# A DLRM tower on one core: Gram products in column halves, twelve look-ups, longer copies

## Chip, cores and metric

The kernel runs on one core of one Trainium2 chip. The metric is device time in microseconds (us), the median of three runs.

## What is computed

For each of 512 samples, 27 ids pick 27 vectors of 128 floats from 27 tables. The products of every pair of a sample's vectors (351 numbers) and 16 dense numbers go through a tower of three layers.

```
e = stack([tbl_f[ids[:, f]] for f in range(27)], axis=1)       # 512 x 27 x 128
z = einsum('bnd,bmd->bnm', e, e)[pairs i < j]                  # 512 x 351
h = concat([z, dense_ctx], axis=1)                             # 512 x 367
h = relu(h @ W_top1 + b_top1); h = relu(h @ W_top2 + b_top2)   # 512, 256 wide
y = h @ W_top3                                                 # 512 x 1
```

## The kernel before

The 512 samples are four tiles of 128. Each engine's order of work is written out by hand; engines wait for each other by semaphores alone.

**Look-ups (up to about 56 us).** Eleven small tables (LOOKED_UP_TABLES, 1000 or 1250 rows) are loaded whole by SP, as 8 or 10 chunks of 125 rows (CHS), into a ring of three. TensorE spreads the table's ids over the partitions (`spread_ids`, L399), ScalarE turns them into `idrel` (L651), and VectorE makes one one-hot matrix a chunk (L582; the last chunk's is ScalarE's, L669). The table is split into a rounded part `hi` (ScalarE, L659) and the rest `lo` (VectorE, L588, two chunks at a time). TensorE multiplies each part with the one-hots (`look_up`, L417 for `hi`, L423 for `lo`), and ScalarE copies the 512 vectors, transposed, to `embT` (`vectors`, L637). One-hots and parts lie in two buffers, so VectorE and ScalarE are at most two look-ups ahead. For the first two tables `hi` and `lo` are awaited in two parts, later in one (`parts`).

**Gathers.** The other sixteen features are gathered row by row by GpSimd (L376), four to a group, four groups a tile. TensorE transposes a group into PSUM (`transposes`, L390) and VectorE (even groups) or ScalarE (odd) copies it to `embT` (`move_vectors`, L546). Six groups are transposed between look-ups (AT_LOOKUP), the rest in the tail.

**Tail.** `embT` holds, for each feature element, tile and sample, 32 places next to each other (27 features and 5 zeroed by L597). A Gram product (L446) takes four neighbouring samples: 122 weight columns against 104 moving ones; of the result only the four 26 x 26 diagonal blocks are used. Eight products are a unit, four units a tile. Three units a tile go into two `gram_ps` buffers, one into `acc` (in the last tile `tr_ps`). VectorE copies samples 0 and 1 of each product to `pairs`, ScalarE samples 2 and 3, in eight copies each a unit (`move_pairs`, L539). `pairs` has seven slots of 128 rows. When a tile is copied, SP moves the rows of the first three slots into free rows of the next three by four DMAs (L346), and then loads a later tile's dense numbers (L325). TensorE then does layer 1 (`h1`, L461: four slots, the first of them needing no moved rows), layer 2 (`h2`, L485) and the output (`y`, L496, with `h2T` as weights and one moving column). The results go to `y_sb` and out in one DMA (L354). STEPS is the order of the tail on TensorE, VectorE and ScalarE alike: the units of tile t, with the transposes of tile t+1 between them, then h1 and h2 of tile t-1. Before the look-ups three warm-up products run on zeros (L504).

Of the kernel before, what the change touches and what calls it, by code (L numbers as in the profile page):

```python
# [33 lines left out]
P = 128  # L34
QUAD = 32
QUADS = P // QUAD
LOOKED_UP_TABLES = [4, 6, 3, 7, 8, 5, 11, 12, 15, 20, 21]
# [39 lines left out]
def build_tower(nc, ids, ids_looked_up, dense_ctx_t, tables, W1, b1, W2, b2, W3, out):  # L77
# [39 lines left out]
    WARM = 3  # L117
# [5 lines left out]
    UNITG = 8  # L123
    UNITS = P // (SG * UNITG)
    WIDTH = SG * (FEATS - 1)
    ROWS = QUAD * (SG - 1) + FEATS - 1

    with ExitStack() as ctx:
# [11 lines left out]
        embT = sb("embT", [P, TILES, P, QUAD])  # L140
# [16 lines left out]
        h2T = sb("h2T", [P, 2, H2C, P])  # L157
        y_sb = sb("y_sb", [P, TILES])
# [8 lines left out]
        gram_ps = pb("gram_ps", [P, 2, UNITG, P])  # L167
# [51 lines left out]
        AT_LOOKUP = {2: ORDER[0], 3: ORDER[1], 5: ORDER[2], 7: ORDER[3], 8: ORDER[4], 9: ORDER[5]}  # L219

        def tr(t, groups):
            return [("transposes", t, g) for g in groups if (t, g) in ORDER[len(AT_LOOKUP):]]

        STEPS = tr(1, [2]) + [("gram", 0, 0)] + tr(1, [3]) + [("gram", 0, n) for n in range(1, UNITS)]
        for t in range(1, TILES - 1):
            STEPS += [("gram", t, 0)] + [("y", t - 2, None)] * (t >= 2) + [("gram", t, 1)] + tr(t + 1, [0])
            STEPS += [("gram", t, 2)] + tr(t + 1, [1]) + [("gram", t, 3), ("h1", t - 1, None)]
            if t + 1 < TILES - 1:
                STEPS += tr(t + 1, [2, 3]) + [("h2", t - 1, None)]
            else:  # L230
                STEPS += tr(t + 1, [2]) + [("h2", t - 1, None)] + tr(t + 1, [3]) + [("y", t - 1, None)]
        t = TILES - 1
        STEPS += [("gram", t, u) for u in range(UNITS)]


        STEPS += [("h1", t - 1, None), ("h1 unmoved slot", t, None), ("h2", t - 1, None), ("h1", t, None),
                  ("y", t - 1, None), ("h2", t, None), ("y", t, None)]
# [30 lines left out]
        SPARE = 2  # L268
        Y_AT = 3 * P + WIDTH

        def unit_buffer(t, n):

            if n == SPARE:
                return 2 if t < LAST else 3
            return (t + (0, 1, None, 0)[n]) % 2

        def unit_ps(t, n):

            if n == SPARE:
                return (acc[:, :, :].rearrange("p b (g c) -> p (b g) c", c=P) if t < LAST  # L280
                        else tr_ps[:, :, :, :].rearrange("p b g c -> p (b g) c"))
            return gram_ps[:, unit_buffer(t, n), :, :]

        def copied_units(t, n):

            for u in reversed(range(UNITS * t + n)):
                if unit_buffer(u // UNITS, u % UNITS) == unit_buffer(t, n):
                    return u + 1
            return 0

        def h1_ps(t, n):
            return acc[:, n // 2, P * (n % 2):P * (n % 2 + 1)] if t < LAST else gram_ps[:, n // 2, 4 * (n % 2), :]
# [14 lines left out]
        def _(sp):  # L307
            def load_table(k):
                f, r = LOOKED_UP[k], k % RING
                if k >= RING:  # L310

                    sp.wait_ge(lo_ready, parts_to(k - RING + 1))
# [68 lines left out]
        def _(pe):  # L381
# [20 lines left out]
            def look_up(k):  # L402
# [16 lines left out]
                for c in range(CHS[k]):  # L419
                    for n, part in enumerate(parts(k)):  # L420
                        if c == part.start:
                            pe.wait_ge(lo_ready, parts_to(k) + n + 1)
                    last = nc.tensor.matmul(acc[:, b, 0:batch], lo[0:ROWS_K, b, c, :], one_hot(k, c),  # L423
                                            start=False, stop=(c == CHS[k] - 1))
                last.then_inc(looked_up, 1)

            def gram(t, n):
# [15 lines left out]
                vectors = embT[:, t, :, :].rearrange("d p f -> d (p f)")  # L443
                for g in range(UNITG):
                    p0 = SG * (UNITG * n + g)
                    last = nc.tensor.matmul(unit_ps(t, n)[0:ROWS, g, 0:WIDTH], vectors[:, QUAD * p0:QUAD * p0 + ROWS],  # L446
                                            embT[:, t, p0:p0 + SG, 1:FEATS], start=True, stop=True)
                last.then_inc(gram_done, 1)

            def h1(t, slots):  # L450

                copied = UNITS * (t + 1) + (SPARE + 1 if t < LAST - 1 else 0)
                pe.wait_ge(pairs_by_dve, copied)
                pe.wait_ge(pairs_by_act, copied)
                pe.wait_ge(w1_loaded, 16)
                for n in range(H1C):
# [10 lines left out]
            def h2(t):  # L467
# [33 lines left out]
            for _ in range(WARM):
                nc.tensor.matmul(tr_ps[:, 1, 0, :], blank[:, :], blank[:, :], start=True, stop=True)  # L504
# [5 lines left out]
            spread_ids(1)  # L510
            for k in range(NK):
# [5 lines left out]
            for kind, t, arg in STEPS:  # L517
# [33 lines left out]
        def _(dve):  # L551
# [20 lines left out]
            for k in range(NK):  # L572
# [11 lines left out]
                for n, c in enumerate(parts(k)):  # L584
# [5 lines left out]
                    last.then_inc(lo_ready, 1)  # L590
# [6 lines left out]
            nc.vector.memset(embT[:, :, :, FEATS:QUAD], 0.0).then_inc(pads_zeroed, 1)  # L597
            for kind, t, arg in STEPS:
# [17 lines left out]
                elif kind == "h2":  # L616

                    dve.wait_ge(h2_done, 2 * t + 2)
                    nc.vector.tensor_scalar(h2T[:, t % 2, 1, :], h2_ps(t, 1), b2_sb[:, 1:2], 0.0,
                                            ALU.add, ALU.max).then_inc(relu2_by_dve, 1)  # L620

            dve.wait_ge(y_done, TILES)
            nc.vector.tensor_copy(y_sb[:, LAST - 1:TILES], gram_ps[:, 0, 0, LAST - 1:TILES]).then_inc(y_copied, 1)

        @block.scalar
        def _(act):
# [116 lines left out]
```

## Time and profile before

| | |
|---|---|
| time, median of 3 runs (lowest to highest) | 117.89 us (117.34 to 118.39) |
| profiled execution: span, first to last instruction | 115.4 us |
| runs less that span | 1.9 to 3.0 us, median 2.45 |
| PE busy (TensorE multiplies) | 108.6 us, 94% |
| PEld busy (TensorE weight loads) | 96.9 us, 84% |
| DVE (VectorE), ACT (ScalarE), POOL (GpSimd) busy | 83.7, 76.4, 67.8 us |

The profile is one execution. Its own time outside the span isn't shown, so the timed runs stand for it. Multiplies are pipelined, and a float32 product appears as two pairs of load and multiply; the distance between starts says more than the busy time. An `x16` in a timeline row is sixteen instructions merged; the time is from the first's start to the last's end. In brackets stands how long the engine was idle before the row, and what it waited for.

### The profile page before, as it was taken

To read this page: it belongs to the slowest core of one execution; us is meant where nothing else is said; L and a number is where in the kernel's file an instruction comes from. 1 tells how busy PE (TensorE), PEld (TensorE's weight loads), DVE (VectorE), ACT (ScalarE), POOL (GpSimd) and SP (SyncE) were. 2 spreads that over 40 slices of the span, in tenths; PEclk is the share of its full clock that TensorE was granted. 3 is DMA by queue.
4 is the path that set the end of the run, shared out by engine and by line. 5 is a ranking of instruction groups with operands and counts; after the bars stand their busy time and mean duration, and the time that the engine had idled before them with its cause. 6 is when DMAs were issued, how large, how long until landed. Compare 5 with 4: busy or idle time off the path is not lost.

```text
span 115.4 us, 2207 instructions
## 1 busy us (share of the span) xinstructions
PE 108.6 (94%) x729; PEld 96.9 (84%) x729; DVE 83.7 (73%) x287; ACT 76.4 (66%) x208; POOL 67.8 (59%) x72
## 2 busy tenths in 40 slices
PE   5599999999989999999799999999999989999991
PEld 4377886888768888887699899999999989999891
DVE  4699699996999996998858989542895416962121
ACT  5456997789958989984369977822778127971210
POOL 2777777777777777787777777776776000000000
PEclk9999999999999999999999999999999999999999
DMA  2898774886548769930221222221221100001000
GB/s 62 252 290 214 165 204 83 230 216 155 129 124 173 196 162 298 351 101 23 77 45 45 71 62 58 64 71 50 60 60 45 40 9 3 0 0 21 0 6 1
DMA packets 5661, 12.16 MB, mean 105 GB/s; under 512 B 2251, under 2 KB 2987, under 8 KB 5522
## 3 DMA queue, kind: packets, MB, share of 16 engines
q1 hardware_dynamic: 3580, 7.80, 25.0%
q0 software_dynamic: 2048, 4.20, 14.5%
q8 instruction: 6, 0.10, 0.4%
q14 instruction: 5, 0.04, 0.1%
q10 hardware_dynamic: 22, 0.02, 0.1%
HBM read 11.77 MB, written 0.00 MB: 102 GB/s over the span
## 4 chain that ended last, share of the span: by engine, by line
PE 70%; DVE 13%; DMA 6%; ACT 5%; issue 2%; SPq 2%
PE gram_ps L446 15%; PE acc L423 14%; PE acc L461 10%; PE acc L417 10%; DMA table<-in_tbl 6%; DVE onehot L582 5%; PE tr_ps L390 5%; PE acc L485 5%; DVE pairs L539 4%; PE gram_ps L461 3%; PE acc L446 3%; DVE lo L588 3%; ACT embT L637 2%; PE tr_ps L485 2%; PE tr_ps L446 1%
## 5 line engine op out<-in xcount | busy, mean ns | idle before, releaser
L376 POOL DMA_INDIRECT emb<-in_tbl,ids_sb x64 | 67.0, 1047 | 20.5 <-issue 19.2
L582 DVE TENSOR_SCALAR onehot<-idrel 125x512 fp32r<-125x512 f32 x81 | 29.1, 429 | 2.9 <-ACT idrel L651 2.8
L417 PE MATMUL acc<-onehot,hi 125*128 125x512 f32 x92 | 25.1, 419 | 1.0 <-DVE onehot L582 1.0
L539 DVE COPY pairs<-gram_ps 26x48 f32<-26x48 f32 (+1 forms) x96 | 19.5, 204 | 8.4 <-PE gram_ps L446 7.1
L539 ACT COPY pairs<-gram_ps 26x48 f32<-26x48 f32 (+1 forms) x96 | 18.7, 194 | 8.5 <-PE gram_ps L446 7.4
L423 PE MATMUL acc<-onehot,lo 125*128 125x512 f32 x92 | 23.4, 397 | 0.6 <-DVE lo L588 0.6
L446 PE MATMUL gram_ps<-embT 128*122 128x104 f32 x192 | 22.3, 270 | 1.2 <-ACT embT L637 0.7
L446 PEld LDWEIGHTS gram_ps<-embT 128*122 128x122 f32 x192 | 21.3, 187 | 1.7 <-ACT embT L637 0.9
L417 PEld LDWEIGHTS acc<-onehot,hi 125*128 125x128 f32 x92 | 17.7, 199 | 5.4 <-ACT hi L659 2.1
L423 PEld LDWEIGHTS acc<-onehot,lo 125*128 125x128 f32 x92 | 17.4, 191 | 5.4 <-DVE lo L588 1.8
L637 ACT COPY embT<-acc 128x512 f32<-128x512 f32 (+2 forms) x12 | 12.3, 1041 | 6.8 <-PE acc L423 6.8
L588 DVE TENSOR_TENSOR lo<-table,hi 125x256 fp32r<-125x256 f32 x46 | 16.3, 412 | 0.0
L659 ACT CAST hi<-table 125x1024 fp32r<-125x1024 f32 (+2 forms) x13 | 12.3, 949 | 3.7 <-DMA table<-in_tbl 3.7
L461 PE MATMUL acc<-pairs,w_sb 128*128 128x128 f32 x96 | 11.4, 277 | 0.0
L461 PEld LDWEIGHTS acc<-pairs,w_sb 128*128 128x128 f32 x96 | 10.9, 192 | 0.2
L390 PE MATMUL tr_ps<-ident,emb 128*128 128x128 f32 x64 | 9.4, 272 | 0.0
L390 PEld LDWEIGHTS tr_ps<-ident,emb 128*128 128x128 f32 x64 | 7.7, 142 | 0.9
L666 ACT ACTIVATE near<-idrel,chunk 125x512 f32<-125x512 f32 x11 | 8.0, 730 | 0.0
L669 ACT ACTIVATE onehot<-near 125x512 fp32r<-125x512 f32 x11 | 7.0, 633 | 0.3
L546 ACT COPY embT<-tr_ps 128x512 f32<-128x512 f32 x8 | 4.9, 610 | 3.0 <-PE tr_ps L390 2.9
L651 ACT ACTIVATE idrel<-gram_ps,base_f 125x512 f32<-125x512 f32 x10 | 6.8, 682 | 0.0
L614 DVE TENSOR_SCALAR h1T<-acc,b_sb 128x128 f32<-128x128 f32 x6 | 1.8, 347 | 5.9 <-PE acc L461 5.9
(51 smaller groups left out, 84.2 us busy)
## 6 DMA issues: line engine op xcount, KB each, us to landing
table<-in_tbl SPq DMA_DIRECT2D x8, 480.0 KB
table<-in_tbl SPq DMA_DIRECT2D x2, 600.0 KB
emb<-in_tbl,ids_sb POOLq DMA_INDIRECT x64, 3.5
w_sb<-in_W SPq DMA_DIRECT2D x1, 1024.0 KB
w_sb<-in_W SPq DMA_DIRECT2D x1, 512.0 KB, 8.9
table<-in_tbl SPq DMA_DIRECT2D x2, 240.0 KB
pairs<-pairs SPq DMA_DIRECT2D x16, 15.0 KB
table<-in_tbl SPq DMA_DIRECT2D x8, 20.0 KB
```

The lines of the kernel that those rows point to most:

```text
L376: pool.indirect_dma_start(emb[:, t % EMB_RING, gathered_features.index(f), :], None, tables[f], bass.IndirectOffsetOnAxis(ids_sb[:, t, f:f ...
L390: last = nc.tensor.transpose(tr_ps[:, n % 2, k, :], emb[:, t % EMB_RING, first + k, :], ident[:, :])
L417: nc.tensor.matmul(acc[:, b, 0:batch], hi[0:ROWS_K, b, c, :], one_hot(k, c), start=(c == 0), stop=False)
L423: last = nc.tensor.matmul(acc[:, b, 0:batch], lo[0:ROWS_K, b, c, :], one_hot(k, c), start=False, stop=(c == CHS[k] - 1))
L446: last = nc.tensor.matmul(unit_ps(t, n)[0:ROWS, g, 0:WIDTH], vectors[:, QUAD * p0:QUAD * p0 + ROWS], embT[:, t, p0:p0 + SG, 1:FEATS], star ...
L461: last = nc.tensor.matmul(h1_ps(t, n), w1_sb[:, a, P * n:P * (n + 1)], pairs[:, t % 2, a + MOVED_SLOTS, :], start=(a == UNMOVED), stop=(a ...
L485: last = nc.tensor.matmul(h2_ps(t, m), w2_sb[:, c, P * m:P * (m + 1)], h1T[:, t % 2, c, :], start=(c == 0), stop=(c == H1C - 1))
L539: last = copy(pairs[QUAD * q:QUAD * q + FEATS - 1, t % 2, a:SLOTS, c0:c0 + UNITG], src.rearrange("r g a -> r a g"))
L582: nc.vector.tensor_scalar(one_hot(k, c), idrel[0:ROWS_K, b, 0:batch], float(c), None, ALU.is_equal).then_inc(onehot_by_dve, 1)
L588: last = nc.vector.tensor_tensor(lo[0:ROWS_K, b, two, :], table[0:ROWS_K, r, two, :], hi[0:ROWS_K, b, two, :], ALU.subtract)
L637: nc.scalar.copy(embT[:, tiles, :, LOOKED_UP[k]], src[:, tiles, :]).then_inc(vectors_out, 1)
L659: nc.scalar.copy(hi[0:ROWS_K, b, c, :], table[0:ROWS_K, r, c, :]).then_inc(hi_ready, 1)
```

## The change

- A Gram product takes two samples: 58 weight columns against 52 moving ones. Two products, one on PSUM partitions 0 to 57, one on 64 to 121, lie at the same columns. Sixteen such pairs are a unit, two units a tile, each with its own `gram_ps` buffer; the units in `acc` and `tr_ps` are gone.
- `embT` lies feature by feature in half tiles: the 64 samples of a half side by side, then the next feature. A product's columns are 64 floats apart; the copies into `embT` write 64 neighbours.
- `move_pairs` has half as many copies, each of 16 products and not 8.
- Twelve tables are looked up; fifteen features are gathered. Eight groups, all of tiles 0 and 1, are transposed between look-ups.
- TensorE awaits `lo` two chunks at a time for every table.
- STEPS is a new list. h1 of tiles 1 and 2 waits for the relu of the h2 before.
- The output layer has W3's single column as weights and `h2T` moving. The first three tiles' outputs are computed together before h1 of tile 3 and stored by a DMA of their own.
- One more warm-up product before the ids, three after the first two spreads.
- The host lays ids and dense numbers by the new sample order.

```
-LOOKED_UP_TABLES = [4, 6, 3, 7, 8, 5, 11, 12, 15, 20, 21]
+LOOKED_UP_TABLES = [4, 6, 3, 7, 8, 5, 11, 12, 9, 15, 20, 21]
-    WARM = 3
+    WARM = 4
+    WARM_AGAIN = 3
-    UNITG = 8
+    HALF = SG // 2
+    UNITG = 16
-    WIDTH = SG * (FEATS - 1)
-    ROWS = QUAD * (SG - 1) + FEATS - 1
+    WIDTH = HALF * (FEATS - 1)
+    ROWS = QUAD * (HALF - 1) + FEATS - 1
-        embT = sb("embT", [P, TILES, P, QUAD])
+        embT = sb("embT", [P, TILES, HALF, QUAD, P // HALF])
-        gram_ps = pb("gram_ps", [P, 2, UNITG, P])
+        gram_ps = pb("gram_ps", [P, 2, UNITG, P // 2])
-        AT_LOOKUP = {2: ORDER[0], 3: ORDER[1], 5: ORDER[2], 7: ORDER[3], 8: ORDER[4], 9: ORDER[5]}
+        AT_LOOKUP = {2: ORDER[0], 3: ORDER[1], 5: ORDER[2], 6: ORDER[3], 7: ORDER[4], 8: ORDER[5], 10: ORDER[6],
+                     11: ORDER[7]}
+        STEPS = [("gram", 0, 0), ("gram", 0, 1), ("transposes", 2, 0), ("gram", 1, 0), ("gram", 1, 1),
+                 ("transposes", 2, 1), ("h1", 0, None), ("transposes", 2, 2), ("h2", 0, None), ("transposes", 2, 3),
+                 ("h1", 1, None), ("gram", 2, 0), ("transposes", 3, 0), ("gram", 2, 1), ("h2", 1, None),
+                 ("transposes", 3, 1), ("transposes", 3, 2), ("h1", 2, None), ("transposes", 3, 3),
+                 ("gram", 3, 0), ("gram", 3, 1), ("h2", 2, None), ("h1 unmoved slot", 3, None), ("y", 2, None),
+                 ("h1", 3, None), ("h2", 3, None), ("y", 3, None)]
...
 def look_up(k):
                 for c in range(CHS[k]):
-                    for n, part in enumerate(parts(k)):
-                        if c == part.start:
-                            pe.wait_ge(lo_ready, parts_to(k) + n + 1)
+                    if c % 2 == 0:
+                        pe.wait_ge(lo_ready, pieces_to(k) + c // 2 + 1)
...
 def gram(t, n):
                 for g in range(UNITG):
-                    p0 = SG * (UNITG * n + g)
-                    last = nc.tensor.matmul(unit_ps(t, n)[0:ROWS, g, 0:WIDTH], vectors[:, QUAD * p0:QUAD * p0 + ROWS],
-                                            embT[:, t, p0:p0 + SG, 1:FEATS], start=True, stop=True)
+                    for h in range(2):
+                        p0 = QUAD * h + UNITG * n + g
+                        last = nc.tensor.matmul(unit_ps(t, n)[P // 2 * h:P // 2 * h + ROWS, g, 0:WIDTH],
+                                                vectors[:, 0:ROWS, p0], embT[:, t, :, 1:FEATS, p0],
+                                                start=True, stop=True)
 def h1(t, slots):
+                if 0 < t < LAST:
+                    pe.wait_ge(relu2_by_act, t)
+                    pe.wait_ge(relu2_by_dve, t)
 def y(tiles):
+                for m in range(H2C):
+                    pe.wait_ge((relu2_by_act, relu2_by_dve)[m], tiles[-1] + 1)
+                    for t in tiles:
+                        last = nc.tensor.matmul(y_ps(t), w3_sb[:, m:m + 1], h2T[:, t, m, :],
+                                                start=(m == 0), stop=(m == H2C - 1))
...
             spread_ids(0)
             spread_ids(1)
+            warm_up(WARM_AGAIN)
...
 def move_pairs(copy, t, n, s):
-                col = (FEATS - 1) * s + QUADS * a + q - 2
+                col = (FEATS - 1) * (s % HALF) + QUADS * a + q - 2
 def move_vectors(copy, t, g):
-                last = copy(embT[:, t, :, f:f + n],
-                            tr_ps[:, tr_index(t, g) % 2, k:k + n, :].rearrange("d f p -> d p f"))
+                last = copy(embT[:, t, :, f:f + n, :].rearrange("d s f p -> d f s p"),
+                            tr_ps[:, tr_index(t, g) % 2, k:k + n, :].rearrange("d f (s p) -> d f s p", s=HALF))
 def vectors(k):
-                    nc.scalar.copy(embT[:, tiles, :, LOOKED_UP[k]], src[:, tiles, :]).then_inc(vectors_out, 1)
+                    nc.scalar.copy(embT[:, tiles, :, LOOKED_UP[k], :], src[:, tiles, :, :]).then_inc(vectors_out, 1)
...
-            nc.vector.memset(embT[:, :, :, FEATS:QUAD], 0.0).then_inc(pads_zeroed, 1)
+            nc.vector.memset(embT[:, :, :, FEATS:QUAD, :], 0.0).then_inc(pads_zeroed, 1)
```

## Rows read from the trace of the kernel before

**Rows 1.** Stretches: us, then busy us of PE, PEld, DVE, ACT, POOL; clock, DMA share, GB/s.

```profile
33.00:56.00 23.00, 23.00 (x109) 18.61 (x107) 21.59 (x59) 18.07 (x26) 18.35 (x16) 1.00 0.64 180
...
93.00:107.00 14.00, 13.67 (x127) 13.61 (x124) 7.30 (x35) 7.80 (x36) 0.00 (x0) 1.00 0.03 6
...
113.50:115.40 1.90, 0.00 (x0) 0.00 (x0) 0.07 (x1) 0.00 (x0) 0.00 (x0) 0.96 0.04 1
```

**Rows 2.** Timeline of weight loads in the tail: start us, us from first to last end.

```profile
80.15 0.53 PEld L496 LDWEIGHTS acc<-w_sb,h2T 128*128 128x128 f32 x4
...
93.92 3.49 PEld L446 LDWEIGHTS gram_ps<-embT 128*122 128x122 f32 x32 [0.39 <-issue]
...
100.74 3.65 PEld L461 LDWEIGHTS acc<-pairs,w_sb 128*128 128x128 f32 x32
```

**Rows 3.** Timeline of VectorE: copies into pairs in tile 3.

```profile
95.97 3.48 DVE L539 COPY pairs<-gram_ps 26x48 f32<-26x48 f32 x16 [2.79 <-PE gram_ps L446]
```

**Rows 4.** Groups by line and shape: busy us, mean ns; copies into pairs.

```profile
L539 DVE COPY pairs<-gram_ps 26x48 f32<-26x48 f32 x48 | 9.5, 198 | 7.7 <-PE gram_ps L446 7.1
...
L539 DVE COPY pairs<-gram_ps 26x56 f32<-26x56 f32 x48 | 10.0, 209 | 0.7
```

**Rows 5.** Timeline of SP's issues: tile 1's row moves, and what waited for them.

```profile
74.18 3.01 SPq L346 DMA_DIRECT2D pairs<-pairs  x4
...
78.46 0.65 SPq L325 DMA_DIRECT2D pairs<-in_ctx_t  x2
```

**Rows 6.** Timeline in tile 3: last copies into pairs, then h1's weight loads.

```profile
101.24 1.72 DVE L539 COPY pairs<-gram_ps 26x48 f32<-26x48 f32 x8
...
107.36 2.75 PEld L461 LDWEIGHTS gram_ps<-pairs,w_sb 128*128 128x128 f32 x24 [0.29 <-issue]
```

**Rows 7.** Timeline of TensorE: two look-ups, the last one, the first Gram products.

```profile
29.47 2.54 PE L417 MATMUL acc<-onehot,hi 125*128 125x512 f32 x10
...
34.74 0.39 PE L399 MATMUL gram_ps<-id_rows_r,pick 128*128 128x512 f32 x1
...
49.75 1.98 PE L423 MATMUL acc<-onehot,lo 125*128 125x512 f32 x8
...
53.45 2.14 PE L423 MATMUL acc<-onehot,lo 125*128 125x512 f32 x8
...
56.72 1.92 PE L446 MATMUL gram_ps<-embT 128*122 128x104 f32 x16 [0.69 <-ACT embT L637]
```

**Rows 8.** Timeline of VectorE in the look-ups.

```profile
13.36 3.22 DVE L582 TENSOR_SCALAR onehot<-idrel 125x512 fp32r<-125x512 f32 x9 [0.93 <-ACT idrel L651]
...
18.17 2.54 DVE L582 TENSOR_SCALAR onehot<-idrel 125x512 fp32r<-125x512 f32 x7
...
36.01 0.68 DVE L546 COPY embT<-tr_ps 128x512 f32<-128x512 f32 x1
...
36.61 2.60 DVE L582 TENSOR_SCALAR onehot<-idrel 125x512 fp32r<-125x512 f32 x7
...
40.47 2.53 DVE L582 TENSOR_SCALAR onehot<-idrel 125x512 fp32r<-125x512 f32 x7
...
53.40 0.27 DVE L595 MEMSET pairs<- 128x256 f32 x1
...
54.42 2.19 DVE L597 MEMSET embT<- 128x2560 f32 x1 [0.48 <-issue]
```

**Rows 9.** Timeline of ScalarE around look-up 1's copies.

```profile
11.78 1.09 ACT L637 COPY embT<-acc 128x512 f32<-128x512 f32 x1
...
12.65 0.68 ACT L651 ACTIVATE idrel<-gram_ps,base_f 125x512 f32<-125x512 f32 x1
...
13.21 1.26 ACT L659 CAST hi<-table 125x1280 fp32r<-125x1280 f32 x1
```

**Rows 10.** Timeline of weight loads: the warm-up products at the start.

```profile
1.05 1.36 PEld L504 LDWEIGHTS tr_ps<-blank 128*128 128x128 f32 x6 [1.05 <-DVE blank L557]
```

**Rows 11.** Timeline of VectorE: the last copy.

```profile
113.41 0.16 DVE L623 COPY y_sb<-gram_ps 128x2 f32<-128x2 f32 x1 [0.47 <-PE gram_ps L496]
```

More of the change, by code:

```diff
@@ L218, in build_tower @@
         ORDER = [(t, g) for t in range(TILES) for g in range(NFG)]
-        AT_LOOKUP = {2: ORDER[0], 3: ORDER[1], 5: ORDER[2], 7: ORDER[3], 8: ORDER[4], 9: ORDER[5]}
[L221 to L237, printed above, removed]
+        AT_LOOKUP = {2: ORDER[0], 3: ORDER[1], 5: ORDER[2], 6: ORDER[3], 7: ORDER[4], 8: ORDER[5], 10: ORDER[6],
+                     11: ORDER[7]}
+        assert TILES == 4 and len(AT_LOOKUP) == 2 * NFG
+        STEPS = [("gram", 0, 0), ("gram", 0, 1), ("transposes", 2, 0), ("gram", 1, 0), ("gram", 1, 1),
[4 more added lines that the diff above has]
+                 ("h1", 3, None), ("h2", 3, None), ("y", 3, None)]
         MOVES = QUADS
@@ L246, in parts_to, with pieces_to @@
             return k + min(k, EARLY)
+        def pieces_to(k):
+            return sum(CHS[:k]) // 2
         def one_hot(k, c):
@@ L267, in build_tower @@
         LAST = TILES - 1
[L268 to L275, printed above, removed]
         def unit_ps(t, n):
[L279 to L282, printed above, removed]
+            return gram_ps[:, n, :, :]
         def copied_units(t, n):
[L286 to L289, printed above, removed]
+            return max(UNITS * (t - 1) + n + 1, 0)
         def h1_ps(t, n):
-            return acc[:, n // 2, P * (n % 2):P * (n % 2 + 1)] if t < LAST else gram_ps[:, n // 2, 4 * (n % 2), :]
+            return (acc[:, n // 2, P * (n % 2):P * (n % 2 + 1)] if t < LAST
+                    else gram_ps[:, n // 2, 8 * (n % 2):8 * (n % 2) + 2, :]
+                    .rearrange("p g c -> p (g c)"))
         def h2_ps(t, m):
@@ L351, in _ @@
                     load_context(t + 2)
+            rows = out.rearrange("(t p) o -> t (p o)", t=TILES)
+            sp.wait_ge(y_copied, 1)
+            sp.dma_start(rows[0:LAST, :], y_sb[0:QUAD * (LAST - 1) + 1:QUAD, 0, :]).then_inc(stored, 16)
             sp.wait_ge(y_copied, 2)
-            sp.dma_start(out.rearrange("(p t) o -> p (t o)", t=TILES), y_sb[:, :]).then_inc(stored, 16)
-            sp.wait_ge(stored, 16)
+            sp.dma_start(rows[LAST:TILES, :], y_sb[0:1, 1, :]).then_inc(stored, 16)
+            sp.wait_ge(stored, 16 * 2)
         @block.gpsimd
@@ L431, in gram @@
                     pe.wait_ge(pads_zeroed, 1)
-                if t == 0 and n == SPARE:
+                if t == 1 and n == 0:
                     pe.wait_ge(vectors_out, NK + 1)
@@ L487, in h2, with y, warm_up @@
                     last.then_inc(h2_done, 1)
-            def y(t):
-                if t == LAST - 1:
-                    pe.wait_ge(relu1_by_act, 2 * TILES)
+            def y(tiles):
                 for m in range(H2C):
-                    pe.wait_ge((relu2_by_act, relu2_by_dve)[m], t + 1)
-                    last = nc.tensor.matmul(y_ps(t), h2T[:, t % 2, m, :], w3_sb[:, m:m + 1],
-                                            start=(m == 0), stop=(m == H2C - 1))
+                    pe.wait_ge((relu2_by_act, relu2_by_dve)[m], tiles[-1] + 1)
+                    for t in tiles:
+                        last = nc.tensor.matmul(y_ps(t), w3_sb[:, m:m + 1], h2T[:, t, m, :],
+                                                start=(m == 0), stop=(m == H2C - 1))
                 last.then_inc(y_done, 1)
+            def warm_up(n):
+                for _ in range(n):
+                    nc.tensor.matmul(tr_ps[:, 1, 0, :], blank[:, :], blank[:, :], start=True, stop=True)
             pe.wait_ge(blank_ready, 1)
-            for _ in range(WARM):
-                nc.tensor.matmul(tr_ps[:, 1, 0, :], blank[:, :], blank[:, :], start=True, stop=True)
+            warm_up(WARM)
             pe.wait_ge(ident_ready, 1)
@@ L528, in _ @@
                 elif kind == "y":
-                    y(t)
+                    y(range(LAST) if t < LAST else [t])
         def move_pairs(copy, t, n, s):
@@ L712 @@
     tiles = ids.shape[0] // P
-    by_group = ids.reshape(QUADS, P // QUADS, tiles, -1).transpose(1, 0, 2, 3).reshape(P, tiles, -1)
+    by_group = ids.reshape(tiles, 2, 2, P // QUADS, -1).transpose(2, 1, 3, 0, 4).reshape(P, tiles, -1)
     places = [(PLACES[i], PLACES[j]) for j in range(len(PLACES)) for i in range(j)]
```

40 lines of the change are left out of this document (19 added, 21 removed).

## The prediction

> **What bounds the kernel now.** I read the busy shares first, then the stretches, then the tail's timeline engine by engine. TensorE has by far the largest. In the tail, behind the look-ups, it and its weight loads fill 13.7 of the 14 us from 93 to 107, VectorE and ScalarE 7.3 and 7.8 [rows 1]. So the tail is TensorE work, laid so that the other waits are covered. The look-up stretch 33 to 56 us is bound twice over: TensorE 23.0 of 23 us, VectorE 21.6.
>
> What sets TensorE's pace in the tail stands in the weight loads [rows 2]. A float32 product is two records of load and multiply. From start to start: L461 (3.65-0.19)/31 = 112 ns, with 128 weight columns and 128 moving; the Gram L446 (3.49-0.19)/31 = 106.5 ns, with 122 and 104; the output layer L496 (0.53-0.19)/3 = 113 ns, with 128 weight columns and one moving. The moving columns don't count; the weight columns do, at 0.87 ns each.
>
> **The Gram products.** Now 128 products of 122 weight columns make 256 records x 106.5 ns = 27.3 us. After, 256 products of 58 columns make 512 records. If the two halves of a pair load one after the other, a record is 58 x 0.87 = 51 ns, 53 with the small fixed part that the two slopes leave, and the sum is 27.3 us again: nothing is gained. If both halves load at once, 27 ns and 13.7 us. No row shows loads into two column halves. Ends: 27 ns; and 106.5 ns, the row as it is with twice the records. The reads are also spread: neighbouring columns, now side by side in memory, will lie 64 floats apart. I take 30 ns, near the lower end, because the halves write different partitions and share no weight column; a unit of 64 records is then G = 1.92 us (now four units of 1.7 us a tile, after two of G).
>
> The Trainium skill's TensorEngine Tiling (Array Packing), Key Properties, says that tiles work independently and can run loads and multiplies in parallel. By that G is 1.7 to 1.9; no run here shows it. Against the change speaks its Advanced Engine Details and Errata, SBUF Cachelines: accesses that each fall on another 16-byte line are penalised; by that G would be longer, as in a rival below.
>
> **The copies into `pairs`.** Now VectorE does 16 in 3.48 us, 0.217 us apart [rows 3]. Its two forms, of 48 and 56 elements, differ by 11 ns [rows 4], so 1.4 ns an element. After, they have 96 and 112: 52 more on average put a copy at 0.217 to 0.29 us, the ends (length costs nothing; 1.4 ns each). Being nearest to the row of the two forms I take 0.275, eight of them 2.2 us a unit; ScalarE has as many and is a little quicker. VectorE's total falls from 128 x 0.217 = 27.8 to 64 x 0.275 = 17.6 us, but it was not the bound; what counts is that two of these batches, 4.4 us, now stand between a tile's first unit and its row moves.
>
> **The row moves**, unchanged, get less cover. SP issues four DMAs in 3.0 us, and the waiter goes on 1.3 us after the last [rows 5]: 74.18 to 78.46 us. In tile 3 VectorE's last copy ends at 102.96, and the weight loads of h1 go on at 107.36 [rows 6]. So 4.4 us from a tile's last copy to its h1. Now h1 of a tile waits behind four Gram units of the next. After, between the second unit of tile 2 and its h1 stand one h2 (1.8 us) and two transposes (0.9), and between the second unit of tile 3 and the rest of its h1 an h2, 8 records of h1 and the joint output products, some 3.4 us.
>
> **The start of the tail, T0.** The twelfth look-up has 10 chunks: TensorE 20 records x 0.227 [rows 7] + a spread of 0.23 = 4.8 us. Two groups of transposes come into the look-ups, 0.7 net with one vector less in each tile. The stall at each of the two 10-chunk tables goes: such a table takes 5.27 us (29.47 to 34.74) where 20 records are 4.53 and the switch from the transposes 0.1, so 0.6 each, since the low parts are now awaited in pairs and the first pair is ready while the high parts still run. 55.6 + 4.8 + 0.7 - 1.2 = 59.9, and ScalarE brings the last vectors 0.3 later. VectorE, alone: its one-hots of look-up 2 wait for ScalarE's idrel [rows 8], which comes after L637; that copy writes 4 bytes every 128 and issues in 0.87 us, against L651's 0.56 for as many elements [rows 9]. Side by side it should cost the latter (ends: 0.56 and 0.87): start at 13.36 - 0.31 = 13.05. From there a table of 10 chunks takes 4.81 us (13.36 to 18.17) and one of 8 3.86 (36.61 to 40.47): 3 x 4.81 + 7 x 3.86 + four vector moves of 0.6 (36.01 to 36.61) = 43.8, to 56.9; then the memsets, 53.40 to 56.61 now, 3.2 us. VectorE is through at 60.1, and the first Gram product waits for its last memset, as now at 56.72 [rows 7]. Both engines give T0 = 60.2.
>
> **Costed at nothing.** The added warm-up products run while TensorE waits for the first ids and the first table; should they lift the clock earlier, the first two look-ups shorten, but VectorE's start at 13.05 hangs on the second table's landing and on ScalarE, so T0 stays. Without that cover they cost at most their own 8 records x 0.21 = 1.7 us [rows 10]. The gathers are 60, not 64, so the last come earlier. In SP's queue one more table load stands ahead of W1, which by VectorE's schedule is then issued over 20 us before the first h1 waits for it. The three early tiles' output products (12 records, nothing to 0.11 us each) and their store lie inside the wait for tile 3's rows.
>
> **The sum.** From T0, the chain: G + 0.35 (a unit's last record to its first copy, as from 93.92 + 16 x 0.1065 to 95.97 [rows 2, 3]) + 4.4 (two units' copies) + 4.4 (rows) + 9.9 (h1(0) 30 x 0.112 = 3.35, transposes 0.45 and 0.35 at 0.11 a record, h2 16 x 0.112 = 1.8, the new wait for its relu 0.35, h1(1) 3.6) + G + 0.35 + 5.0 (copies 2.2, a vector move 0.6, copies 2.2) + 4.4 (rows) + 4.6 (h1(2) 3.35, transposes 0.35, ScalarE's move with its signals 0.9) + G + 0.35 + 4.4 + 4.4 (rows) + 7.6 (24 records of h1(3) 2.7, h2 1.8, relu and y 1.1, copy and store 2.0, as now from 113.41 to the end [rows 11]). That is 3G + 50.1 = 55.9. Span 60.2 + 55.9 = 116.1, against 115.4. The timed median 117.89 is 2.45 above the profiled span: **118.5 us**. TensorE is given about 14 us and then stands before tiles 0, 2 and 3 about as long.
>
> **Rivals.**
> *Loads in turn (slower).* The records stay at 53 ns. Then TensorE binds the units: 8G + 37.5 from T0 (eight units in line; h1, h2 and transposes between them 11.4; from tile 2's last unit to tile 3's first 0.35 + 2.2 + 4.4 + 3.35 + 1.25; behind the last 0.35 + 2.2 + 4.4 + 7.6), equal to the chain at G = 2.5, a record of 39 ns. With 3.41: 60.2 + 64.8 + 2.45 = 127.4. For it: weight columns alone set the pace in every row. Against it: a load runs beside the multiply before it already.
> *Spread reads (slower).* The halves overlap but each read costs what ScalarE's spread write costs, 0.87/0.56 = 1.6 times: 48 ns, G = 3.1, 124.8; with loads in turn too, 96 ns would give 149. The one row with such a stride is a write [rows 9]. The Trainium skill's SBUF Cachelines rule, named above, gives this case; that row agrees with it.
> *The clock falls (slower).* TensorE stands 4 to 5 us before h1(2) and some 3 before h1(3). The clock reads 0.96 over the last 1.9 us, in which TensorE ran nothing [rows 1], so it fell within that. At the lower level a 128-column record takes (1.36-0.33)/5 = 0.21 us [rows 10]: 30 records cost 3.0 us more, the 24 of tile 3 2.4. About 121.5.
> *VectorE cheaper (faster).* A copy's price is its issue: 1.73 us a unit whatever its length. The chain loses 0.75 + 0.9 + 0.75: 116.1. For it: nearly all of a copy's 0.2 us is there whatever its form; against it: the 11 ns between the forms.
>
> **How the numbers follow.** Chances: forecast 0.40, loads in turn 0.19, spread reads 0.10, clock 0.11, VectorE cheaper 0.20. About 1% (1.2 us) is what a measurement here can tell. The forecast's own range, 115.5 to 121 (T0 by 0.7, copies by 1, G from 27 to 40 ns), gives 0.09 faster, 0.22 same, 0.09 slower; the last rival 0.16 faster and 0.04 same; the others are slower. So faster 0.25, same 0.26, slower 0.49. The range 115.0 to 127.5 leaves out the upper half of the loads in turn, the worst of the spread reads and a few hundredths below.
>
> **What would show it.** Gram records 27 to 39 ns apart: the chain binds; over 39: TensorE. First Gram product near 60.2, with a VectorE memset ending just before. Copies 0.27 to 0.29 apart. TensorE idle 4 to 5 us before h1 of tile 2, with SP's four row DMAs inside, and a granted clock below 1 behind it if the third rival holds. It is wrong if the rows' 4.4 us don't show as idle TensorE, or if the tail from T0 is under 53 us.

## The result, and the profile after

The changed kernel takes 135.88 us (median of 4 runs, 135.01 to 136.72) where the kernel before takes 117.88 (117.34 to 118.39): a ratio of 1.153, 95% interval 1.147 to 1.159. The forecast was 118.5, the range 115.0 to 127.5. The profiled span is 133.2 us against 115.4. A few executions of a kernel come out over 1.5% above its fastest; the ratios leave them out, the medians and ranges don't.

First the costliest groups after: line, engine, operation, tile and shapes, count | busy us, mean ns of one | idle us before.

```profile
L434 PE MATMUL gram_ps<-embT 128*58 128x52 f32 x512 | 33.1, 313 | 1.9 <-ACT embT L627 1.2
L434 PEld LDWEIGHTS gram_ps<-embT 128*58 128x58 f32 x512 | 32.4, 227 | 2.9 <-ACT embT L627 1.6
L529 DVE COPY pairs<-gram_ps 26x96 f32<-26x96 f32 (+1 forms) x64 | 16.5, 258 | 22.3 <-PE gram_ps L434 21.6
```

The Gram products were to shrink from 27.3 us to 15.4 (512 records of 30 ns); their loads alone now take 32.4. The timelines say where: weight loads from the first Gram product, VectorE's two neighbours of that moment, and the end of tiles 2 and 3.

```profile
60.18 8.11 PEld L434 LDWEIGHTS gram_ps<-embT 128*58 128x58 f32 x128 [1.64 <-ACT embT L627]
...
99.53 0.30 PEld L453 LDWEIGHTS acc<-pairs,w_sb 128*128 128x128 f32 x2
103.45 3.42 PEld L453 LDWEIGHTS acc<-pairs,w_sb 128*128 128x128 f32 x30 [3.62 <-DMA pairs<-pairs]
106.79 0.36 PEld L378 LDWEIGHTS tr_ps<-ident,emb 128*128 128x128 f32 x3
107.97 8.10 PEld L434 LDWEIGHTS gram_ps<-embT 128*58 128x58 f32 x128 [0.82 <-issue]
...
122.86 5.19 PEld L453 LDWEIGHTS gram_ps<-pairs,w_sb 128*128 128x128 f32 x24 [2.98 <-issue]
```

```profile
57.92 2.19 DVE L587 MEMSET embT<- 128x2560 f32 x1 [0.48 <-issue]
64.49 2.16 DVE L529 COPY pairs<-gram_ps 26x96 f32<-26x96 f32 x8 [4.38 <-PE gram_ps L434]
...
96.87 2.16 DVE L529 COPY pairs<-gram_ps 26x96 f32<-26x96 f32 x8 [1.80 <-PE gram_ps L434]
...
116.26 2.16 DVE L529 COPY pairs<-gram_ps 26x96 f32<-26x96 f32 x8 [1.76 <-PE gram_ps L434]
```

The first row holds two units, 128 records, in 8.11 us. Less the last load's own 0.227 us, a Gram record comes every (8.11-0.227)/127 = 62 ns. The record of [rows 2] took 106.5 ns but had twice the samples, so for the same samples it is 124 against 106.5. The stretches (length, busy us of PE, PEld, DVE, ACT, POOL; then the granted clock) show TensorE full until the first row move that it waits for, and the clock after the last:

```profile
60.00:78.00 18.00, 17.79 (x268) 17.49 (x269) 7.74 (x29) 6.46 (x28) 13.59 (x15) 1.00 0.21 57
78.00:100.00 22.00, 21.79 (x243) 20.88 (x242) 8.93 (x31) 8.52 (x30) 3.44 (x4) 1.00 0.07 20
100.00:116.00 16.00, 11.96 (x162) 11.73 (x161) 3.09 (x11) 3.01 (x11) 0.00 (x0) 1.00 0.02 5
116.30:123.00 6.70, 3.72 (x37) 3.12 (x37) 2.38 (x9) 2.50 (x10) 0.00 (x0) 0.94 0.05 9
122.90:128.40 5.50, 5.50 (x26) 5.50 (x27) 0.37 (x2) 0.74 (x2) 0.00 (x0) 0.50 0.02 3
```

The span is 17.8 us longer: 3.5 of it before the first Gram product (60.2 against 56.7 [rows 7], as forecast), 14.3 behind it.

### The profile page after: what moved, and what is told of

The parts are those of the page before. It is cut to its first block, busy times and chain, and to the rows that moved or that the text cites. A ratio compares the mean times of both kernels' runs of the same rounds, so it can differ in the third digit from the quotient of the medians.

```text
span 133.2 us, 2656 instructions
## 1 busy us (share of the span) xinstructions
PE 121.3 (91%) x1010; PEld 108.0 (81%) x1010; DVE 79.9 (60%) x237; ACT 65.5 (49%) x149; POOL 62.2 (47%) x68
## 3 DMA queue, kind: packets, MB, share of 16 engines
HBM read 12.15 MB, written 0.00 MB: 91 GB/s over the span
## 4 chain that ended last, share of the span: by engine, by line
PE 76%; DMA 10%; DVE 4%; SPq 3%; issue 3%; POOL 2%; ACT 0%
PE gram_ps L434 25%; PE acc L405 15%; PE acc L410 15%; PE acc L453 8%; DMA emb<-in_tbl,ids_sb 5%; PE tr_ps L378 5%; PE gram_ps L453 4%; SPq L331 3%; DVE pairs L529 3%; DMA pairs<-pairs 3%; PE acc L473 3%; POOL emb L364 2%; DMA ids_sb<-in_ids 2%; PE gram_ps L387 1%; DVE h2T L609 1%
## 5 line engine op out<-in xcount | busy, mean ns | idle before, releaser
L364 POOL DMA_INDIRECT emb<-in_tbl,ids_sb x60 | 61.3, 1022 | 19.4 <-issue 18.0
L434 PE MATMUL gram_ps<-embT 128*58 128x52 f32 x512 | 33.1, 313 | 1.9 <-ACT embT L627 1.2
L434 PEld LDWEIGHTS gram_ps<-embT 128*58 128x58 f32 x512 | 32.4, 227 | 2.9 <-ACT embT L627 1.6
L572 DVE TENSOR_SCALAR onehot<-idrel 125x512 fp32r<-125x512 f32 x90 | 32.8, 433 | 0.5 <-ACT idrel L641 0.4
L529 DVE COPY pairs<-gram_ps 26x96 f32<-26x96 f32 (+1 forms) x64 | 16.5, 258 | 22.3 <-PE gram_ps L434 21.6
L529 ACT COPY pairs<-gram_ps 26x96 f32<-26x96 f32 (+1 forms) x64 | 15.3, 238 | 26.7 <-PE gram_ps L434 26.0
L405 PE MATMUL acc<-onehot,hi 125*128 125x512 f32 x102 | 26.7, 404 | 0.3 <-ACT hi L649 0.3
L410 PE MATMUL acc<-onehot,lo 125*128 125x512 f32 x102 | 25.1, 389 | 0.0
L627 ACT COPY embT<-acc 128x512 f32<-128x512 f32 (+2 forms) x13 | 7.1, 551 | 11.1 <-PE acc L410 11.1
L604 DVE TENSOR_SCALAR h1T<-acc,b_sb 128x128 f32<-128x128 f32 x6 | 1.8, 346 | 12.9 <-PE acc L453 12.9
L453 PE MATMUL gram_ps<-pairs,w_sb 128*128 128x128 f32 x32 | 6.6, 392 | 3.0 <-DMA pairs<-pairs 2.7
L453 PEld LDWEIGHTS gram_ps<-pairs,w_sb 128*128 128x128 f32 x32 | 6.2, 296 | 3.4 <-issue 3.0
```

Source lines behind the costliest of these rows:

```text
L364: pool.indirect_dma_start(emb[:, t % EMB_RING, gathered_features.index(f), :], None, tables[f], bass.IndirectOffsetOnAxis(ids_sb[:, t, f:f ...
L405: nc.tensor.matmul(acc[:, b, 0:batch], hi[0:ROWS_K, b, c, :], one_hot(k, c), start=(c == 0), stop=False)
L434: last = nc.tensor.matmul(unit_ps(t, n)[P // 2 * h:P // 2 * h + ROWS, g, 0:WIDTH], vectors[:, 0:ROWS, p0], embT[:, t, :, 1:FEATS, p0], sta ...
L453: last = nc.tensor.matmul(h1_ps(t, n), w1_sb[:, a, P * n:P * (n + 1)], pairs[:, t % 2, a + MOVED_SLOTS, :], start=(a == UNMOVED), stop=(a ...
L529: last = copy(pairs[QUAD * q:QUAD * q + FEATS - 1, t % 2, a:SLOTS, c0:c0 + UNITG], src.rearrange("r g a -> r a g"))
L572: nc.vector.tensor_scalar(one_hot(k, c), idrel[0:ROWS_K, b, 0:batch], float(c), None, ALU.is_equal).then_inc(onehot_by_dve, 1)
```

## The experiments

Two theories at the start: the records cost 62 ns because neighbouring columns lie 64 floats apart (spread reads), or because the two column halves hinder each other (halves in turn). In the first three and the fifth to seventh experiments the products read other columns of `embT` than the reference's, so that memory steps can be set freely; the number of products and all else stay. In the cuts, `flat` is a tile's vectors as one row of floats. The timeline rows are weight loads. The first eight experiments are single runs.

**Both operands side by side.**

```
-  vectors[:, 0:ROWS, p0], embT[:, t, :, 1:FEATS, p0],
+  flat[:, 64 * p0:64 * p0 + ROWS], flat[:, 64 * p0:64 * p0 + WIDTH],
```

> Changed kernel, but each Gram product reads its 58 weight columns and its 52 moving columns from neighbouring floats of embT (wrong vectors, same counts, same PSUM places). Theory S (columns 64 floats apart are what makes a record dear; the halves overlap): a pair of half records, now 125 ns from start to start, falls to 53 to 60 ns, a unit from 4.0 to 1.7 to 1.95 us, and the chain of the forecast binds: span 115 to 118. Theory H (the column-half form itself is dear, since no load hides behind a multiply in it): the pair stays at 110 to 125 ns, the unit at 3.6 to 4.0, the span at 131 to 134.

Measured: 120.4 us (before, beside it, 117.19), span 118.6.

```profile
59.62 3.52 PEld L435 LDWEIGHTS gram_ps<-embT 128*58 128x58 f32 x128 [1.54 <-ACT embT L628]
...
70.49 3.42 PEld L454 LDWEIGHTS acc<-pairs,w_sb 128*128 128x128 f32 x30 [1.96 <-DMA pairs<-pairs]
...
77.80 3.42 PEld L454 LDWEIGHTS acc<-pairs,w_sb 128*128 128x128 f32 x30 [0.67 <-DMA pairs<-pairs]
...
92.73 4.90 PEld L454 LDWEIGHTS acc<-pairs,w_sb 128*128 128x128 f32 x30 [3.62 <-DMA pairs<-pairs]
...
109.56 4.34 PEld L454 LDWEIGHTS gram_ps<-pairs,w_sb 128*128 128x128 f32 x24 [2.98 <-issue]
```

A record takes (3.52-0.133)/127 = 26.7 ns: the lower end that the prediction named. So the halves do overlap, and the reads make the difference to the changed kernel. Of the 14.6 us between the two spans 0.6 lies ahead of the first Gram product, where the kernels are alike; the 14.0 behind it are the reads'. The Gram loads are 32.4 - 14.2 = 18.2 us shorter, so some 4 us of that came back as waits which the long products had covered, 1.96 and 0.67 before the first layers of tiles 0 and 1 among them. This kernel is the one that the prediction's chain described, with 55.9 us from the first Gram product to the end. Here that is 118.6 - 59.6 = 59.0 us, and 3.1 of it is the half clock in two first layers: the 4.90 us of tile 2 where 3.42 is the price at full clock, and the 4.34 of tile 3 where the eighth experiment has 2.76. Without them it is the forecast's 55.9.

```profile
92.50:95.90 3.40, 3.17 (x15) 3.17 (x16) 0.00 (x0) 0.00 (x0) 0.00 (x0) 0.51 0.00 0
...
109.50:112.90 3.40, 3.31 (x15) 3.34 (x16) 0.00 (x0) 0.74 (x2) 0.00 (x0) 0.50 0.02 5
```

The clock's column, third from the end, reads 0.51 and 0.50 in the stretch behind each of the two longest stalls.

**One operand at a time.**

```
second:  flat[:, 64 * p0:64 * p0 + ROWS], embT[:, t, :, 1:FEATS, p0],
third:   vectors[:, 0:ROWS, p0],          flat[:, 64 * p0:64 * p0 + WIDTH],
```

> Changed kernel, only the 58 weight columns read from neighbouring floats; the 52 moving columns stay 64 floats apart. S with the cost in the weight loads: pair 60 to 75 ns, unit 1.9 to 2.4 us, span 116 to 120. S with the cost in the moving columns: pair 100 to 125 ns, span 129 to 134. H: pair 110 to 125 ns.

> Changed kernel, only the 52 moving columns read from neighbouring floats; the 58 weight columns stay 64 floats apart. S with the cost in the weight loads: pair 95 to 115 ns, unit 3.0 to 3.7, span 126 to 131. S with the cost in the moving columns: pair 60 to 75 ns, span 116 to 120. H: 110 to 125 ns.

Measured: 128.15 and 128.06 us. Moving columns spread (first two rows), then weights spread:

```profile
60.38 6.12 PEld L435 LDWEIGHTS gram_ps<-embT 128*58 128x58 f32 x128 [1.61 <-ACT embT L628]
67.22 5.86 PEld L435 LDWEIGHTS gram_ps<-embT 128*58 128x58 f32 x128 [0.17 <-issue]
```

```profile
60.26 6.61 PEld L435 LDWEIGHTS gram_ps<-embT 128*58 128x58 f32 x128 [1.66 <-ACT embT L628]
```

A record takes (5.86-0.157)/127 = 45 ns with the moving columns spread, (6.61-0.195)/127 = 50.5 with the weights spread, 62 with both, 26.7 with neither. Spread moving columns alone add 18 ns, spread weights alone 24, both together 35. So the price lies in both operands, and neither of the two expectations that put it into one operand holds for both runs: a pair took 90 ns with near weights, which is in none of that run's bounds, and 101 with near moving columns, which is in the bounds for dear weight loads. That the two prices don't quite add up would fit loads running beside multiplies; no run shows that apart.

**The halves one after the other.** All 16 products of the lower half of a unit, then all of the upper, spread as in the change.

```
-  for g in range(UNITG):
-      for h in range(2):
+  for h in range(2):
+      for g in range(UNITG):
```

> Changed kernel, but a unit does all sixteen products of one column half and then all of the other. If the halves overlap only when they alternate, a record takes 110 to 125 ns by itself, a unit 7 to 8 us, and the span grows by 25 to 32 us, to 158 to 165. If the engine takes 62 ns a record whatever the order, unit 4.0 and span 133 as in the changed kernel.

Measured: 160.07 us.

```profile
59.49 14.72 PEld L434 LDWEIGHTS gram_ps<-embT 128*58 128x58 f32 x128 [1.49 <-ACT embT L627]
75.36 14.73 PEld L434 LDWEIGHTS gram_ps<-embT 128*58 128x58 f32 x128 [0.33 <-issue]
```

A record takes (14.72-0.227)/127 = 114 ns, nearly twice 62. The granted clock was 0.50 in most of these rows, so half clock is a rival for the doubling. It is out: within a unit of tile 2 the clock fell from 1.00 to 0.50 after 105 us, and the pace stayed, (3.69-0.227)/28 = 124 ns before and (3.60-0.227)/27 = 125 behind it (two windows of the same unit, up to 105.10 and from 105.80).

```profile
101.61 3.69 PEld L434 LDWEIGHTS gram_ps<-embT 128*58 128x58 f32 x29
...
105.63 3.60 PEld L434 LDWEIGHTS gram_ps<-embT 128*58 128x58 f32 x28
```

So in the changed kernel the two halves of a pair already run side by side, and what runs side by side is a record of 114 ns or more. Overlap, for these spread columns, comes from alternating. So "halves in turn" is out, and spread reads stand alone.

**How far apart is too far.** Both operands with a step of 2 floats, then of 4.

```
-  vectors[:, 0:ROWS, p0], embT[:, t, :, 1:FEATS, p0],
+  flat[:, 56 * p0:56 * p0 + S * (ROWS - 1) + 1:S], flat[:, 56 * p0:56 * p0 + S * (WIDTH - 1) + 1:S],
```

> Changed kernel, each Gram product reads its weight columns and moving columns 2 floats (8 bytes) apart (wrong vectors, same counts). Theory L (a column is dear when it lies on another 16-byte line than the one before): half of the columns are on a new line, record 27 to 40 ns, span 117 to 122. Rival D (any distance between columns costs the same): record 62 ns, span 131 to 134.

> As the run before with columns 4 floats (16 bytes) apart: every column on its own line. L: record 60 to 64 ns as at 64 floats, span 130 to 134. Rival F (only far distances cost, by banks or pages): record 27 to 40 ns, span 117 to 122.

Measured: 122.37 us at 2 floats, 132.52 at 4.

```profile
60.09 3.62 PEld L435 LDWEIGHTS gram_ps<-embT 128*58 128x58 f32 x128 [1.59 <-ACT embT L628]
```

```profile
61.44 7.05 PEld L435 LDWEIGHTS gram_ps<-embT 128*58 128x58 f32 x128 [1.50 <-ACT embT L628]
```

(3.62-0.134)/127 = 27.4 ns at 8 bytes, (7.05-0.205)/127 = 53.9 at 16, 62 at 256. The first step is as good as free. The second has (53.9-26.7)/(62-26.7) = 77% of the price of the largest; the 60 to 64 ns expected were a little too many, and why distance beyond 16 bytes costs another 8 ns stays open. The Trainium skill's Advanced Engine Details and Errata, SBUF Cachelines, says that lines are 16 bytes and that two hits on a line absorb its latency. The runs agree: with two columns in 16 bytes next to nothing is lost, with one most of it.

**Whole products, spread.** The kernel before with its 122 and 104 columns 32 floats apart.

```
+  at = UNITG * n + g
+  vectors[:, at:at + QUAD * (ROWS - 1) + 1:QUAD], vectors[:, at:at + QUAD * (WIDTH - 1) + 1:QUAD]
```

> Kernel before with its whole Gram products (122 weight and 104 moving columns, four units a tile) reading both operands 32 floats apart (wrong vectors). If spread reads are dear without column halves too, a record goes from 106.5 to 200 to 240 ns (e4's 115 ns for 58 + 52 columns, by the columns) and the span grows by 24 to 34 us, to 139 to 150. If only the column-half form suffers, the record stays at 107 and the span at 115.

Measured: 143.32 us, span 141.5.

```profile
67.58 10.03 PEld L447 LDWEIGHTS gram_ps<-embT 128*122 128x122 f32 x48
...
113.72 6.69 PEld L447 LDWEIGHTS gram_ps<-embT 128*122 128x122 f32 x32 [0.39 <-issue]
```

A record takes (6.69-0.300)/31 = 206 ns, not 106.5 [rows 2]; the clock was 0.74 in that row, but the first one, at 1.00, gives (10.03-0.300)/47 = 207. The price is the layout's, with or without halves; the halves win some of it back (124 ns for the same samples, though at 256 bytes and not 128).

**The clock.** The changed kernel with 14 products on zeros behind the joint output products, to keep TensorE at work before the first layer of tile 3.

```
+  for _ in range(14):
+      nc.tensor.matmul(acc[:, 0, 0:P], blank[:, :], blank[:, :], start=True, stop=True)
```

> Changed kernel with 14 products of zeros behind the joint output products, while TensorE waits for tile 3's rows. If the idle wait lets the clock fall, the clock now reads 1.00 in the 24 records of h1(3), which then take 2.7 us instead of 5.5, and the span is 130 to 131.5. If the clock falls for another reason, span 133 to 134.

Measured: 133.31 us, span 131.5.

```profile
102.65 5.05 PEld L453 LDWEIGHTS acc<-pairs,w_sb 128*128 128x128 f32 x30 [3.61 <-DMA pairs<-pairs]
...
120.94 3.20 PEld L522 LDWEIGHTS acc<-blank 128*128 128x128 f32 x28 [0.23 <-issue]
124.06 2.76 PEld L453 LDWEIGHTS gram_ps<-pairs,w_sb 128*128 128x128 f32 x24
```

The 24 records took 2.76 us and not 5.19: the half clock there was worth 2.4 us. But now it fell behind the other stall, before tile 2's first layer (5.05 us and not 3.42), where in the changed kernel's profile it hadn't. So of the gain 1.6 is lost again, and of the 1.7 us between the spans 0.8 is only an earlier first Gram product (59.41 against 60.18). Up to tile 2 the two kernels run the same program, so whether the clock falls behind a stall of 3.6 us isn't the same in each execution. It is a few us beside the 14 of the reads.

**Samples apart again.** A version that keeps the halves, the twelfth look-up and the long copies, with `embT` sample by sample as before (and the copies into it, the zeroed places and the host's sample order to match).

```
-  embT = sb("embT", [P, TILES, HALF, QUAD, P // HALF])
+  embT = sb("embT", [P, TILES, P, QUAD])
-  vectors[:, 0:ROWS, p0], embT[:, t, :, 1:FEATS, p0],
+  vectors[:, 64 * p0:64 * p0 + ROWS], embT[:, t, 2 * p0:2 * p0 + 2, 1:FEATS],
```

> The change with the vectors sample by sample again: each sample's 32 features lie side by side, so the weight columns and the moving columns of a half product are neighbours but for the pad between the two samples. ScalarE's copies of looked-up vectors and the copies of transposed vectors write 32 floats apart, as in the kernel before. If the read step alone is the cause: a record every 26 to 30 ns, a half-tile unit pair (128 records) 3.4 to 3.8 us, the span 116 to 121 us and the time 118.5 to 123.5, about the first experiment's 120.4 and at most 1 us above it for the dearer writes of the vectors. If reads across the 2 x 32 float blocks or the writes cost as much as the change's reads: over 125. If the rest of the change is worth something once the reads are near: under 117.

Measured: 121.76 us (121.05 to 125.08) beside 117.07, ratio 1.036 (1.028 to 1.045); span 119.9. That is inside the first expectation, but 1.4 us above the first experiment where at most 1 was expected.

```profile
L434 PEld LDWEIGHTS gram_ps<-embT 128*58 128x58 f32 x512 | 14.2, 133 | 3.8 <-ACT embT L627 2.1 <-issue 1.4 <-DVE pairs L529 0.2
L627 ACT COPY embT<-acc 128x512 f32<-128x512 f32 (+2 forms) x13 | 13.5, 1051 | 6.5 <-PE acc L410 6.4
```

```profile
60.24 3.52 PEld L434 LDWEIGHTS gram_ps<-embT 128*58 128x58 f32 x128 [2.09 <-ACT embT L627]
...
92.95 5.92 PEld L453 LDWEIGHTS acc<-pairs,w_sb 128*128 128x128 f32 x30 [3.62 <-DMA pairs<-pairs]
...
110.81 4.27 PEld L453 LDWEIGHTS gram_ps<-pairs,w_sb 128*128 128x128 f32 x24 [2.99 <-issue]
```

The Gram loads take 14.2 us and not 32.4, and a record 26.7 ns again, now with the right columns. ScalarE's copy of looked-up vectors costs 1051 ns again instead of 551, and the first Gram product comes at 60.27 instead of 60.21: the layout's quick writes bought nothing for the start of the tail. Yet the kernel is slower than before, because TensorE stands 3.6 and 3.0 us before two first layers and goes on at a mean granted clock of 0.55 and 0.63.

**The same, in another order.** Only STEPS differs: the Gram products of tile 2 ahead of tile 1's first layer, those of tile 3 ahead of tile 2's.

```
   ...
+  ("transposes", 2, 1), ("transposes", 2, 2), ("h1", 0, None), ("transposes", 2, 3), ("h2", 0, None),
+  ("gram", 2, 0), ("transposes", 3, 0), ("gram", 2, 1), ("h1", 1, None), ("transposes", 3, 1),
+  ("h2", 1, None), ("transposes", 3, 2), ("transposes", 3, 3),
+  ("gram", 3, 0), ("gram", 3, 1), ("h1", 2, None), ("h1 unmoved slot", 3, None), ("h2", 2, None),
   ("y", 2, None), ("h1", 3, None), ("h2", 3, None), ("y", 3, None)]
```

> The same kernel, and the steps in another order: the Gram products of tile 2 go ahead of the first dense layer of tile 1, and those of tile 3 ahead of that of tile 2, so that a first layer is always issued two steps or more behind the copies whose rows it needs. If the waits on the row moves (1.8 + 3.4 + 2.7 us in the first experiment, and the clock falls behind them) are what is left: no wait over 1.5 us ahead of a first layer, no first layer at half clock, TensorE's work from the first Gram product added up (3.6 + 3.8 Gram, 3.8 each first layer, 2 each second, 0.66 each set of transposes) about 45.5 us, the span 108 to 112 us and the time 110.5 to 115, 3 to 6% faster than the kernel before. If other waits take their place (copies behind each other on VectorE and ScalarE, the buffer of the pairs): 116 or more.

Measured: **109.21 us** (108.94 to 110.98) beside 117.07, ratio 0.932 (0.925 to 0.939); span 107.0, granted clock 1.0 throughout.

```profile
60.47 3.52 PEld L434 LDWEIGHTS gram_ps<-embT 128*58 128x58 f32 x128 [2.00 <-ACT embT L627]
...
71.33 3.42 PEld L453 LDWEIGHTS acc<-pairs,w_sb 128*128 128x128 f32 x30 [1.50 <-DMA pairs<-pairs]
...
81.31 3.65 PEld L453 LDWEIGHTS acc<-pairs,w_sb 128*128 128x128 f32 x32
...
92.30 3.65 PEld L453 LDWEIGHTS acc<-pairs,w_sb 128*128 128x128 f32 x32
...
99.59 2.75 PEld L453 LDWEIGHTS gram_ps<-pairs,w_sb 128*128 128x128 f32 x24 [0.22 <-issue]
```

Of the waits on row moves one is left, 1.5 us, and no first layer runs at half clock. The 12.9 us to the span of the kernel above are waits and the clock behind them: from the first Gram product on TensorE is idle 4.3 us and not 12.4, and busy, for the same instructions, 42.3 us and not 47.2. It beats both kernels, and lies 1.3 us below the expected range.

**The order alone**, with the change's spread columns.

> The change as it is, its columns 64 floats apart, with only the order of the experiment before it. If Gram records at 62 ns set the pace wherever they stand and the order removes only waits: 8 units dearer by 2.3 us each than side by side, 18 us above the other kernel of this order, the span 126 to 130 and the time 128.5 to 132.5. If the order hid the dear products behind something (they had been waiting): under 126. If the long products cover nothing: 135 as it was.

Measured: 124.81 us, span 123.0.

```profile
L434 PEld LDWEIGHTS gram_ps<-embT 128*58 128x58 f32 x512 | 32.5, 227 | 2.9 <-ACT embT L627 1.6 <-DVE embT L536 0.8 <-issue 0.3
```

One run. Its number meets the second expectation ("under 126"), its account is nearer to the first: the span is 16.0 us above the other kernel of this order, where the loads are 32.5-14.2 = 18.3 us longer, so the dear products set the pace and little of their price was hidden. The long products cover the one wait of 1.5 us, and the first Gram product is 0.4 earlier. The first expectation had 18 us on a base of 108 to 112; the base was 107.0. Even in the order that hides the moves, the change's layout alone keeps it slower than before.

## Why the prediction was wrong, point by point

- **The step that failed: the Gram record, "I take 30 ns, near the lower end".** It measured 62. The step named two unknowns, whether halves overlap and whether spread reads cost, and reasoned only on the first (other partitions, no shared weight column). That half was right: 26.7 ns side by side. The other half was taken as free against the one row that spoke of it [rows 9]. The Trainium skill's Advanced Engine Details and Errata, SBUF Cachelines, which the prediction cited, spoke against it too. G was 4.0 us instead of 1.92, and eight units in line, not the chain, set the tail.
- **The rival that came was "spread reads", and its size was off too.** It borrowed ScalarE's ratio for a spread write, 1.6; TensorE's reads cost 62/26.7 = 2.3. So 124.8 became 135.9, and the range, which left out "the worst of the spread reads", missed. Its chance of 0.10 was too small for a read that no row of TensorE showed. The other half of the doubt got 0.19 as "loads in turn", and its 53 ns doesn't quite follow from the rows: 106.5 ns at 122 columns and 112 at 128 leave 1.5 ns fixed, so 51 ns at 58.
- **The formula for a TensorE-bound tail held.** 8G + 37.5 with G = 64 x 0.0621 = 3.97 gives 69.3; with the first Gram product at 60.2 and 2.4 for the half clock in tile 3 the span would be 131.9; it was 133.2. Some 0.5 of the rest is tile 3's second layer at the fallen clock (2.41 us, not 1.86). The other 0.8 is the net of small terms: the rows of the eight units add up to 32.45 us where 8G is 31.8, and layers and transposes between the first six take 12.15 and not 11.4, while the two parts behind them are shorter by 0.3 and 0.4.
- **The start, T0 = 60.2: right in sum.** VectorE's last memset ends at 57.92 + 2.19 = 60.11, forecast 60.1, and the first Gram product follows (its row names ScalarE, whose copies were through at 59.65). That it fits to the tenth is partly luck: look-up 2's one-hots start at 12.42, straight behind VectorE's own work, not at 13.05 behind ScalarE, and 0.6 is lost again later, 0.40 of it in a wait for `idrel` at 48.51. TensorE's side was 0.9 too late (its last look-up ends at 58.96, not 59.9), harmlessly.
- **The copies: right.** 2.16 us for eight on VectorE, forecast 2.2. "VectorE cheaper", with 1.73, is out.
- **The row moves: right in size, half hidden.** From the last copy to the first layer 103.45 - (96.87 + 2.16) = 4.4 us in tile 2, 122.86 - (116.26 + 2.16) = 4.4 in tile 3, as in [rows 6]. Before tile 0's first layer there is no wait: the long Gram products of tile 1 cover it. Side by side it was there (1.96 us in the first experiment).
- **"The clock falls" happened besides, and wasn't a case of its own.** 2.4 us in tile 3; the forecast named the same stall and the same 2.4. In this profile it didn't fall behind the stall before tile 2's first layer, for which the forecast had 3.0. It should have been a term added to every case with that stall, not one with a chance of 0.11.
- **The verdict behind it stood even with cheap reads.** With the reads side by side the forecast's chain gives 120.4 and 121.8 us, slower than before by 3 to 4%: what halved products save, TensorE waits away before `pairs`. It took the new order to turn it into a gain.

## What to carry to other kernels

A layout that is good for the writer can be bad for the reader: count who reads it how often before turning it round, and let TensorE's float32 columns lie at most 8 bytes apart. When a bound engine's work is halved, write the list of its steps anew at once: whatever used to cover each transfer is now too short, and each uncovered wait may cost a second time in the clock. A cost that no row shows for this engine and this access is a case of its own with both its ends in the range.

## What the runs showed of the hardware that was not expected

The price of spread float32 columns for TensorE has a cliff between 8 and 16 bytes (27.4 and 53.9 ns a record) and less beyond it (62 at 256 bytes); 122 weight and 104 moving columns at 128 bytes take 206 ns, not 106.5.

Records of spread columns keep their pace, or nearly, when the granted clock halves. In the second experiment, with the moving columns spread, the clock was 0.50 over more than half of the first two units:

```profile
60.00:62.50 2.50, 2.09 (x46) 2.12 (x48) 0.31 (x1) 0.00 (x0) 1.89 (x2) 1.00 0.21 53
62.50:65.90 3.40, 3.40 (x75) 3.40 (x71) 2.06 (x8) 1.91 (x8) 2.68 (x3) 0.50 0.25 65
67.30:73.00 5.70, 5.70 (x127) 5.70 (x128) 4.30 (x15) 3.29 (x14) 4.18 (x6) 1.00 0.24 60
```

71 loads in 3.40 us at 0.50 are some 48 ns each, 128 in 5.70 at 1.00 some 45, while a dense 128-column record goes from 0.112 to 0.21 us [rows 2, 10]. And the clock fell with TensorE at work. In the fourth experiment, with spread products one half at a time, it read 0.50 in stretches in which PE was busy in 30.70 of 30.70 us and in 17.10 of 17.10; ahead of the second one PE had been busy in 13.39 of 13.60 us, at 1.00.

```profile
48.00:61.00 13.00, 11.90 (x62) 9.79 (x61) 10.93 (x26) 7.08 (x12) 10.19 (x10) 1.00 0.47 156
61.00:91.70 30.70, 30.70 (x257) 30.17 (x257) 8.22 (x31) 7.08 (x30) 16.12 (x18) 0.50 0.16 42
91.70:105.30 13.60, 13.39 (x117) 13.06 (x116) 2.88 (x9) 3.25 (x10) 0.00 (x0) 1.00 0.03 6
105.30:122.40 17.10, 17.10 (x125) 16.57 (x124) 5.17 (x18) 4.18 (x17) 0.00 (x0) 0.50 0.01 2
```

Why it fell there, no run tells apart.
